# Rotor step: trace times cosine and sine, and their sum, issued on GpSimd and not on VectorE

### What does this kernel compute?

```python
def _L0_attn_b_ref(x, Wk, Wv, Wo, freqs):
    v = (x @ Wv.T).astype(jnp.complex64)
    t = jnp.arange(T, dtype=jnp.float32)
    rotors = jnp.exp(1j * (t[:, None] * freqs[None, :])).astype(jnp.complex64)
    memory_trace = jnp.cumsum(v * rotors[None, :, :], axis=1)
    retrieved = jnp.real(memory_trace * jnp.conj(rotors)[None, :, :])
    return retrieved @ Wo.T
...
x = x + _L0_attn_a_ref(_layernorm(x), ...)
x = x + _L0_ffn_ref(_layernorm(x), ...)
x = x + _L0_attn_b_ref(_layernorm(x), ...)
x = x + _L0_ffn_ref(_layernorm(x), ...)
```

### What does the change do?

`rotor_back`, the last three operations of a rotor step, is taken from VectorE's stream and put into GpSimd's, in the first of the two loops that GpSimd runs for a place of the table, so ahead of that place's transfers. VectorE now signals the semaphore `traced` at the end of the scans, and GpSimd waits for it.

```diff
@@ GpSimd @@
                     if part == "odds":
                         odds_power(i)
+                    if part == "rotor_back":
+                        pool.wait_ge(sem("traced"), i + 1)
+                        pool.wait_ge(sem("trig"), 2 if i // B < GROUPS // B // 2 else 4)
+                        for k, table in enumerate((cos_t, sin_t)):
+                            ins = pool.tensor_tensor(vc[:, k, :], trace[:, k, :], table[:, positions_of(i)], ALU.mult)
+                        link(ins)
+                        if i:
+                            pool.wait_ge(sem("out_mm"), i)
+                        pool.tensor_tensor(retr[:, :], vc[:, 0, :], vc[:, 1, :], ALU.add).then_inc(sem("retr"), 1)
                     if part == "rotor_power":
@@ VectorE @@
                             ins = dve.tensor_tensor_scan(trace[:, k, :], ones_row[:, :], vc[:, k, :], before, ALU.mult, ALU.add)
-                        link(ins)
+                        ins.then_inc(sem("traced"), 1)
+                        dve.wait_ge(sem("traced"), i + 1)
                         dve.tensor_copy(carry[:, i % B, :], trace[:, :, GW - 1])
-                    if part == "rotor_back":
-                        for k, table in enumerate((cos_t, sin_t)):
-                            ins = dve.tensor_tensor(vc[:, k, :], trace[:, k, :], table[:, positions_of(i)], ALU.mult)
-                        link(ins)
-                        if i:
-                            dve.wait_ge(sem("out_mm"), i)
-                        dve.tensor_tensor(retr[:, :], vc[:, 0, :], vc[:, 1, :], ALU.add).then_inc(sem("retr"), 1)
```

### What does the profiler show before the change?

The page is one execution under the profiler, slowest core; times in us unless marked ns, Lnnn a source line. Parts: engine busy times, 40 slices in busy tenths (PEclk is TensorE's granted clock), DMA queues, the critical chain, the costliest instruction groups (busy, mean ns, idle before and its releaser), DMA issues.

```text
span 933.7 us, 28078 instructions
## 1 busy us (share of the span) xinstructions
PE 629.2 (67%) x11031; PEld 537.9 (58%) x11031; DVE 615.7 (66%) x1571; ACT 368.4 (39%) x824; POOL 467.3 (50%) x547
## 2 busy tenths in 40 slices
PE   0560365554368788887789969996697387997950
PEld 0540254453257667666578857885576256886840
DVE  5899869566843335656667647887588677874731
ACT  3270254522122123223366636563455145554530
POOL 3139242282444333744485770566725767276614
PEclk9775557855555666756599979999699589998985
DMA  7116000300000000000123432332222123334512
GB/s 224 19 46 203 0 3 1 92 5 3 1 4 4 5 5 5 4 16 19 56 91 93 132 96 75 96 99 71 76 80 59 43 78 114 94 112 115 145 57 59
DMA packets 81809, 58.35 MB, mean 62 GB/s; under 512 B 9996, under 2 KB 76306, under 8 KB 81428
## 3 DMA queue, kind: packets, MB, share of 16 engines
q1 hardware_dynamic: 69652, 36.35, 13.7%
q0 software_dynamic: 8192, 16.79, 5.9%
q10 hardware_dynamic: 3840, 3.42, 1.2%
HBM read 28.22 MB, written 28.31 MB: 61 GB/s over the span
## 4 chain that ended last, share of the span: by engine, by line
POOL 27%; PE 24%; issue 20%; DVE 11%; DMA 2%; ACT 1%; POOLq 0%; DVEq 0%; ACTq 0%
POOL xs L829 11%; POOL yg L896 9%; PE quad L1150 9%; PE bank L1150 2%; PE quad L1396 2%; PE bank L1322 2%; DVE xres L1844 2%; PE quad L1370 2%; PE quad L1372 1%; PE quad L1371 1%; DVE xres L1601 1%; POOL rstd L804 1%; POOL early_w L752 1%; DMA yg<-yd,idx 1%; PE bank L1381 1%
## 5 line engine op out<-in xcount | busy, mean ns | idle before, releaser
L896 POOL DMA_INDIRECT yg<-yd,idx x128 | 127.8, 999 | 93.2 <-DMA yd<-ysb 40.8
L829 POOL DMA_INDIRECT xs<-hrow,idx x128 | 132.5, 1035 | 39.1 <-issue 35.9
L1370 PE MATMUL quad<-w_hi,hi 128*128 x184 | 85.0, 462 | 36.8 <-DVE vact L1896 29.1
L1396 PE MATMUL quad<-w2t,hmt 128*128 x736 | 109.4, 284 | 0.6 <-ACT ysb L1129 0.6
L1116 ACT ACTIVATE gs<-quad 128x256 f32<-128x256 f32 x184 | 70.4, 385 | 88.2 <-PE quad L1372 88.2
L1396 PEld LDWEIGHTS quad<-w2t,hmt 128*128 128x128 f32 x736 | 98.5, 195 | 0.9 <-issue 0.8
L1770 DVE STREAM_TRANSPOSE state<-quad 128x64 f32<-128x64 f32 x128 | 31.9, 250 | 96.5 <-PE quad L1150 95.3
L1896 DVE TENSOR_SCALAR vact<-quad 128x256 f32<-128x256 f32 x184 | 72.7, 419 | 25.1 <-ACT gs L1116 24.3
L1150 PE MATMUL quad<-step,state 32*32 32x48 f32 x2048 | 68.1, 258 | 14.4 <-issue 9.0
L1150 PE MATMUL quad<-pkx,ex_u 32*32 32x48 f32 x2048 | 69.3, 256 | 10.4 <-issue 10.4
L1372 PE MATMUL quad<-w_hi,lo 128*128 x184 | 75.8, 412 | 0.0
(11 more groups left out here) (264 smaller groups left out, 1534.4 us busy)
## 6 DMA issues: line engine op xcount, KB each, us to landing
xb<-xs SPq DMA_DIRECT2D x92, 128.0 KB, 2.5
yd<-ysb SPq DMA_DIRECT2D x92, 128.0 KB, 1.9
xs<-zeros SPq DMA_DIRECT2D x11, 512.0 KB, 2.9
xc<-in_L_attn_a_out_dram SPq DMA_DIRECT2D x2, 1024.0 KB
w1n<-in_L_ffn_dense_w_dram ACTq DMA_DIRECT2D x1, 2048.0 KB, 14.0
xs<-hrow,idx POOLq DMA_INDIRECT x128, 2.2
yg<-yd,idx POOLq DMA_INDIRECT x128
out_dram<-xres SPq DMA_DIRECT2D x8, 256.0 KB, 2.5
```

The costliest lines, as they stand in the source:

```text
L829: pool.indirect_dma_start(xs[ROWS_AT[s]], bass.IndirectOffsetOnAxis(idx[s][:, k, t:t + 1], 0), hrow[:, tile + t, :], None).then_inc(sem(f" ...
L896: pool.indirect_dma_start(yg[c % 2][:, k, q, :], None, yd[ROWS_AT[s]][0:2 * stage_pairs(s) * P, :], bass.IndirectOffsetOnAxis(idx[s][:, k, ...
L1370: pe.matmul(bank[2 + k][:, :], hi[n % 2][:, k, :], high, start=True, stop=False)
L1396: pe.matmul(dest, hmt[n % 2][:, k, c, :], w2_of[:, expert, c, :].rearrange("p a d -> p (a d)"), start=(c == 0), stop=False)
```

### What were the times without the change?

| | before |
|---|---|
| time, median of 3 executions | 935.32 us |
| the profiled execution: its own time | 935.45 us |
| the profiled execution: span of its trace | 933.7 us |
| TensorE busy | 629.2 us (67%) |
| VectorE busy | 615.7 us (66%) |
| ScalarE busy | 368.4 us (39%) |
| GpSimd busy | 467.3 us (50%) |
| chain that ended last: GpSimd, TensorE, "issue", VectorE | 27%, 24%, 20%, 11% |

### Did it help?

Run time went up by 2.3%.

With the three operations on GpSimd the kernel takes 957.29 us (median of 4 executions, 955.88 to 958.29), against 935.50 us for the kernel before beside it (4 executions). The ratio is 1.0234, 95% interval 1.0215 to 1.0252: 21.8 us slower. The profiled execution took 958.29 us, its span is 956.2 us.

A forecast was written before the change was run, and what follows sets the result against it. GpSimd, not VectorE, was taken to bound the kernel where the rotor steps run. Plus 19 us for products in transfer trains, less perhaps 3 us of VectorE's relief, gave about 16 us slower: 951 us, 8 times in 10 between 943 and 961.

The forecast's parts named there:

- these stretches: Where the rotor steps run, 560 to 860 us: GpSimd's scatters and gathers alone are 40% of the chain that ended last.
- a line between a 256-column and a 1024-column operation: GpSimd's 128x512 product, from 740 ns and 2351 ns: 1.28 us each, 3.8 us a step, 31 us in all.
- the price hangs on the place: Across the eight rotor steps: groups meeting an idle GpSimd cost nothing, those in trains of transfers on the chain 3.8 us each.
- short slack (3): Group 3 pushes gathers that end 4.6 us before GpSimd is wanted again: nearly no cost.
- The five: Groups 1, 2, 5, 6 and 7, in transfer trains the chain follows: 11 us for the first three, 7.6 for two.
- The late `retr`: Groups 6 and 7: GpSimd runs some 3 us behind VectorE, TensorE and `rotor_mul` wait; mostly overlaps the same delay.
- The sum: Whole kernel: plus 19 us from the groups, against perhaps 3 us of relief; about 16 us slower, 951 us.
- The relief of VectorE: Stretches bounded by TensorE and VectorE: of 16.4 us taken from VectorE, perhaps 3 us gained.
- The strongest way to the other side: Transfers have unseen slack hiding the products, VectorE's relief counts in half the steps: about 927 us; faster by over 0.2%: 0.05.

### Why was the prediction right?

The cause of the loss is the time that the three operations take in GpSimd's queue, ahead of indirect transfers that the next stage of experts or the next decision on VectorE waits for. The number that shows it: with VectorE's work left as it was and three memsets of 1.25 us each put at the same eight places of GpSimd's order, the kernel takes 957.4 us against 937.0 (ratio 1.022), and with three extra products there 958.2 against 936.1 (1.023); the change itself has 1.023.

Point by point:

- That GpSimd and not VectorE bounds these stretches was right. With the two products and nearly all of the sum left out on VectorE, and nothing put on GpSimd, the kernel took 935.3 us against 937.0 (ratio 0.9987, interval 0.9968 to 1.0007), though VectorE was busy for 11.8 us less.
- That a product on GpSimd takes 1.28 us, by a line between a 256-column and a 1024-column operation, was right: 1.28 us in the median, and 3.7 us for a step in a train of scatters.
- That the price hangs on the place was right. With the three of the eight groups (512 rows each) that meet an idle GpSimd (0, 4) or short slack (3) moved alone it took 938.1 us against 936.1 (2.9 us by the ratio), with the five others alone 953.0 against 936.1 (17.3 us). The five were put at 3.8 us each, 19 us; in the changed kernel's trace GpSimd's transfers come 19.2 us later across them, and group 1, which might have kept some slack, kept none.
- The late `retr` was placed wrongly and weighed rightly. It was expected late in groups 6 and 7; TensorE waited 3.7 us for it there, but 11.2 us in group 5 (6.1 before) and 4.2 in group 2 (0.2 before). That this mostly overlaps GpSimd's own delay is borne out: with memsets on GpSimd instead, TensorE waited 6.3 us for `retr`, as before the change, and the time was 957.4 us all the same. Signalling `retr` at GpSimd's turn, with a memset of 0.10 us and no products, took 939.1 us against 936.1 (2.6 us by the ratio), but TensorE waited only 6.7 us for `retr` in it, so it says little of the lateness.
- The sum was 16 us and 951 us, and the measured loss 21.8 us and 957.3. Three terms bear on the gap. Nothing was set for the time behind the last rotor step, where another 3.1 us come in: 1.2 between 799 and 816 us, 1.3 between 885 and 906 (times of the kernel before). In the first of these TensorE was busy for 17.4 of 18.2 us, with 121 matrix products for 113 before: it had work left over. In the second TensorE's granted clock was 0.91 in the trace after and 0.99 before (1.00 is the full 2.4 GHz), for 104 matrix products in each, and PE's busy time 16.1 us for 14.9. Why the clock was lower there is open; in the run with memsets the same two stretches brought 1.0 and 0.3 us. Group 3 (with group 4) was set at nearly nothing; the transfers come 1.1 us later across the two in the changed kernel, though not where they were moved without the others. The relief of VectorE was set at 3 us; alone it measured 1.2, with an interval from 3.0 us faster to 0.7 slower, so that it is too large isn't certain.
- The strongest way to the other side was slack in the transfers that the chain doesn't show, and a relief that counts. The first is refuted by the runs with extra products and with memsets, which lose the whole time with nothing taken from VectorE, the second by the run with VectorE's work left out.

What stays open: the lateness that comes from the products' own length wasn't run by itself. The run with memsets has no later `retr`, no relief and no held-up VectorE, and its ratio is 1.0222 (1.0177 to 1.0266) where the change has 1.0234 (1.0215 to 1.0252). So these three together come to about nothing, within some 5 us. The run with extra products agrees at 1.0234, but VectorE was held up more in it, and part of its loss came in at other places (3.5 us around group 4).

### What carries over to other kernels?

An engine at 50% busy may be the one that bounds: ask whether what it issues (here indirect transfers, 1.27 us apart) gates the next stage, and price a moved operation by its place in that queue, full length in a train (3.5 us a step here), little in a gap (2.9 us for three steps here). Work taken from VectorE, 66% busy but with 11% of the chain of waits, was worth nothing that could be measured. To tell occupancy from a late result, put idle work of the same length at the same places and leave the rest alone; then look in its trace whether the rest was left alone. Extra products held VectorE up, memsets didn't.

### What did the runs show of the hardware?

A VectorE operation with both inputs in SBUF can stand still while GpSimd's products with inputs in SBUF run. In the run with extra products on GpSimd and the rotor step left on VectorE, `hmid`, a product in the experts, took 4.13 us beside 3.74 us of products, where it takes 0.69: it stood through all three and not only the one that was running. Even an operation on a single partition (1x168) took 4.18 us where it takes 0.31. It happened in the changed kernel too, where the row of `hmid` has a mean of 751 ns for 694 before:

```profile
680.45 1.31 POOL L909 TENSOR_TENSOR vc<-trace,cos_t 128x512 f32<-128x512 f32 x1
680.47 3.07 DVE L1903 SCALAR_TENSOR_TENSOR hmid<-gs,vact 128x512 f32<-128x512 f32 x1
681.71 1.27 POOL L909 TENSOR_TENSOR vc<-trace,sin_t 128x512 f32<-128x512 f32 x1
683.05 1.61 POOL L913 TENSOR_TENSOR retr<-vc 128x512 f32<-128x512 f32 x1
683.46 0.41 DVE L1892 TENSOR_TENSOR lo<-bank,hi 128x256 fp32r<-128x256 f32 x1
683.59 0.42 PEld L1390 LDWEIGHTS bank<-ident,hmid 128*128 128x128 f32 x4 [2.02 <-DVE hmid L1903]
```

It ended at 683.54, 0.56 us after the second product; the third product began at 683.05 and took 1.61 us where others take 1.27, which fits that it was held in turn. It isn't always VectorE that gives way: beside the second product of group 4 `hmid` kept its 0.69 us and GpSimd's product took 1.74. VectorE's operations with one input, or with one of two in PSUM, kept their time (`vact` 0.42 us, `lo` 0.41). Beside memsets on GpSimd nothing of this was seen: 0.76 us at most in 92 operations. The Trainium skill, SBUF — State Buffer, section "SBUF: two separate sides", tells of a port pair that the two engines share as an exclusive lock, taken by a VectorE operation with two SBUF inputs only against a GpSimd operation that reads SBUF. The traces agree: 4.13 us beside products that read, 0.69 beside memsets. What it adds to the whole time can't be told from nothing, as the run with memsets (1.0222) and the one with products (1.0234) don't differ beyond their intervals.
